# Three cross-attentions on one core's TensorE: fp32 products by head pairs in the wide one, products on each head's own 64 rows in the other two

**Trace summary.** The page is one execution under the profiler, slowest core; times in us unless marked ns, Lnnn a source line. Parts: engine busy times, 40 slices in busy tenths (PEclk is TensorE's granted clock), DMA queues, the critical chain, the costliest instruction groups (busy, mean ns, idle before and its releaser), DMA issues. The chain is left out here.

```text
span 762.8 us, 9860 instructions; the slowest of 8 cores (752.3 to 762.8 us)
## 1 busy us (share of the span) xinstructions
PE 544.8 (71%) x3803; PEld 268.3 (35%) x3827; DVE 364.8 (48%) x628; ACT 281.5 (37%) x382; POOL 160.0 (21%) x187
## 2 busy tenths in 40 slices
PE   4692379998489763469897999764843238899865
PEld 2471232332156541014454555461522122233222
DVE  3542278771333545434746551143834118677334
ACT  3230015768222334013455356241231110566842
POOL 3310000000323364000345366024121120000002
PEclk9997559999775787556999899966675655799975
DMA  4365200000250009970909000004026520000000
GB/s 98 51 72 62 36 1 1 1 1 2 61 137 1 22 11 122 120 91 16 115 1 120 11 2 1 2 0 106 2 60 82 70 38 1 1 1 1 1 1 7
DMA packets 25781, 29.17 MB, mean 38 GB/s; under 512 B 8306, under 2 KB 18194, under 8 KB 25730
## 3 DMA queue, kind: packets, MB, share of 16 engines
q1 hardware_dynamic: 25542, 28.34, 25.9%
q0 software_dynamic: 192, 0.20, 0.1%
HBM read 9.59 MB, written 0.13 MB: 13 GB/s over the span
## 5 line engine op out<-in xcount | busy, mean ns | idle before, releaser
L1524 DVE TENSOR_REDUCE mx<-ps 128x2 f32<-128x802 f32 (+1 forms) x158 | 126.3, 830 | 68.4 <-PE ps L1435 66.3
L1492 ACT ACTIVATE probs<-ps 128x1024 f32<-128x1024 f32 (+1 forms) x104 | 105.0, 1025 | 36.7 <-PE ps L1424 35.3
L1978 DVE TENSOR_REDUCE mx<-ps 128x2 f32<-128x802 f32 (+1 forms) x81 | 64.5, 815 | 73.6 <-PE ps L1848 72.3
L1435 PE MATMUL ps<-kt,qs 128*128 128x401 bf16 x256 | 82.3, 401 | 10.4 <-DVE mx L1524 6.5
L1848 PE MATMUL ps<-ka,qa 128*128 128x401 bf16 x128 | 43.1, 409 | 39.1 <-DMA ka<-k 22.2
L1930 ACT ACTIVATE probs<-ps 128x1024 f32<-128x1024 f32 (+1 forms) x52 | 52.6, 1023 | 49.7 <-PE ps L1838 44.7
L1424 PE MATMUL ps<-qs,kt 128*128 128x512 bf16 (+1 forms) x184 | 59.4, 395 | 12.6 <-ACT qs L1484 9.1
L1451 PE MATMUL ps<-probs,v 128*9 128x256 f32 (+1 forms) x832 | 65.1, 385 | 0.7 <-ACT probs L1492 0.4
L2021 POOL TENSOR_TENSOR q_pieces<-q_pieces,probs 128x1024 f32<-128x1024 f32 x20 | 48.4, 2421 | 30.9 <-ACT probs L1930 29.9
L1837 PE MATMUL ps<-qa,ka 128*128 128x256 bf16 (+1 forms) x208 | 51.4, 282 | 1.4 <-ACT qb L1921 1.2
L1838 PE MATMUL ps<-qb,kb 66*128 66x256 bf16 (+1 forms) x208 | 51.3, 282 | 0.0
(11 more groups left out here) (384 smaller groups left out, 851.6 us busy)
## 6 DMA issues: line engine op xcount, KB each, us to landing
ka<-k SPq DMA_DIRECT2D x16, 400.2 KB, 12.5
kt<-k SPq DMA_DIRECT2D x24, 200.1 KB
kb<-k SPq DMA_DIRECT2D x8, 400.2 KB, 14.5
kt<-pad_rows SPq DMA_DIRECT2D x4, 400.2 KB
li<-in_L_xattn_a_li_w SPq DMA_DIRECT2D x6, 256.0 KB, 4.7
qa<-q_pieces SPq DMA_DIRECT2D x4, 256.0 KB, 6.7
ctx_s<-in_ctx_t SPq DMA_DIRECT2D x2, 400.2 KB, 4.9
qs<-q_pieces SPq DMA_DIRECT2D x18, 32.0 KB
```

What stands on the lines that cost most here:

```text
L1435: ins = pe.matmul(bank(step, i)[:, 0:CH], qs[:, g, j, tok:tok + P], kt[:, g, lo:lo + CH], start=True, stop=True)
L1492: act.activation(pr[0:m, u % 3, :], pair[0:m].rearrange("p a n -> p (a n)"), ACT.Exp, scale=scale).then_inc(s_free, 1)
L1524: dve.tensor_reduce(mx[:, n % 2, i0:i0 + count], src, AX_X, ALU.max).then_inc(freed(step), 1)
L1978: dve.tensor_reduce(mx[:, n % 2, i0:i0 + count], src, AX_X, ALU.max).then_inc(freed(step), 1)
```

**Old kernel.**

| what | value |
|---|---|
| median of 3 runs | 762.06 us |
| the profiled execution's own time / its span (slowest core) | 764.6 / 762.8 us |
| TensorE matmul / VectorE / ScalarE / GpSimd busy | 544.8 / 364.8 / 281.5 / 160.0 us |
| split attention of layer 0, its 104 to 199 us | granted clock 0.50 to 116, then 0.99 |
| wide attention, its 280.7 to 494.2 us | 213.5 us |
| of it before the first score tile, to 342.1 us | 61.4 us, granted clock 0.65 then 0.50 |
| its 342.1 to 380 / 380 to 420 / 420 to 460 / 460 to 494.2 us | granted clock 0.82 / 0.93 / 0.95 / 0.98 |
| split attention of layer 3, its 660 to 741 us | granted clock 0.96 |

**Task.**

```python
# layer 1 (wide): D = 32, H = 16
q = jnp.einsum('bsc,hcd->bhsd', xn, wq)          # 256 queries
k = jnp.einsum('btc,hcd->bhtd', yn, wk)          # 1601 keys
v = jnp.einsum('btc,hcd->bhtd', yn, wv)
a = jax.nn.softmax(jnp.einsum('bhsd,bhtd->bhst', q, k) * D ** (-0.5), axis=-1)
o = jnp.einsum('bhst,bhtd->bhsd', a, v)
x_out = x + o.transpose(0, 2, 1, 3).reshape(..., H * D) @ li1_w + li1_b
# layers 0 and 3 (split): the same with D = 8, H = 16
```

**Patch.** In `split_cross`, a product of one head uses only that head's 64 rows of `kt` and `qs`; score tiles take two matmuls of 256 columns on the two row halves, into two banks, where one of 512 columns ran on 128 rows. In `wide_cross` the bf16 pieces, their cuts and their DMAs are gone: products are fp32 matmuls on the 32 rows that a head has in `qf` and `kf`. A step is two heads by two key tiles (56 steps); the matmuls of the maxima of the next two heads, which lie on the other rows, are issued between the score matmuls. The maximum is added by a third product of 2 rows, 512 columns. Score tiles turn in three single banks, maxima in two pairs of banks. The output projection runs after each head pair, and the division is done on its result.

```diff
 # split_cross, scores and maxima
-                            ins = pe.matmul(pair[0:m, i, :].rearrange("p (j n) -> p j n", j=2),
-                                            kt[:, g, P * t:P * t + m], qs[:, g, :, :], start=True, stop=True)
+                            for j in range(2):
+                                half = slice(CC * j, CC * j + CC)
+                                ins = pe.matmul(pair[0:m, j, S * i:S * i + S], kt[half, g, P * t:P * t + m],
+                                                qs[half, g, j, :], start=True, stop=True)
...
-                        ins = pe.matmul(bank(step, i)[:, 0:CH], qs[:, g, j, tok:tok + P], kt[:, g, lo:lo + CH],
+                        half = slice(CC * j, CC * j + CC)
+                        ins = pe.matmul(bank(step, i)[:, 0:CH], qs[half, g, j, tok:tok + P], kt[half, g, lo:lo + CH],
                                         start=True, stop=True)
 # wide_plan
+    for p in range(PAIRS - 1):
+        for i, T in enumerate((0, 0, 1, 2, 3, 3, 4, 5)):
+            maxes[p, T].append(("max", p + 1, i))
...
+    plan = [("bank", "qproj", 0)] + [("bank", "kproj", 0, c) for c in range(4)]
+    for i in range(8):
+        plan.append(("pair", "max", 0, i))
+        if i < 6:
+            plan.append(("bank", "vproj", i))
+    plan += [("cut", 0), ("bank", "neg", 0)]
+    for p in range(PAIRS):
+        for T in range(KSTEPS):
+            plan.append(("scores", p, T, tuple(maxes[p, T])))
...
+            if T == 1 and p:
+                plan.append(("pair", "turn", p - 1))
+            if T:
+                plan.append(("weigh", p, T - 1))
+            plan += [("bank",) + e for e in extra[p, T]]
+        if p + 1 < PAIRS:
+            plan.append(("bank", "neg", p + 1))
+        plan += [("weigh", p, KSTEPS - 1), ("take", p)]
 # wide_cross, TensorE
-                        for j in range(4):
-                            o = pair[0:m, j // 2, S * (j % 2):S * (j % 2) + S]
-                            pe.matmul(o, ka[:, n % WBUF, j, P * t:P * t + m], qa[:, j, n, :], start=True, stop=False)
-                            ins = pe.matmul(o, kb[0:66, n % WBUF, j, P * t:P * t + m], qb[0:66, j, n, :], start=False, stop=True)
...
+            def max_product(of, i):
+                tok, lo = item(of[2])
+                r, n = rows(of[1], i), of[1] // 2
+                return pe.matmul(two(of)[:, i, 0:CH], qf[r, n, tok:tok + P], kf[r, n, lo:lo + CH], start=True, stop=True)
...
+                    o = [bank(("scores", p, T, i)) for i in range(2)]
+                    wait_bank_reuse(pe, ("scores", p, T, 1))
...
+                    for at, t in enumerate(tiles):
+                        m = rows_in(t)
                         for i in range(2):
+                            pe.matmul(o[i][0:m, S * at:S * at + S], kf[rows(p, i), n, P * t:P * t + m], qf[rows(p, i), n, :],
+                                      start=(at == 0), stop=False)
+                        if at < len(items):
...
+                            wait_pair_reuse(pe, of)
+                            max_product(of, 0)
+                            max_product(of, 1).then_inc(pair_full, 1)
+                    m, wide = rows_in(tiles[0]), len(tiles)
+                    for i in range(2):
+                        r = slice(rows(p, i).start, rows(p, i).start + 2)
+                        shift = nq[r, p % 2, :].rearrange("p (a n) -> p a n", a=1).broadcast_to([2, wide, S])
+                        pe.matmul(o[i][0:m, 0:S * wide].rearrange("p (a n) -> p a n", a=wide), ones_b[r, 0:m], shift,
+                                  start=False, stop=True).then_inc(bank_full, 1)
 # ScalarE, per step
+                    for i in range(2):
+                        of = ("scores", p, T, i)
+                        wait_bank_full(act, of)
+                        act.activation(pr[0:m, s % RINGS, i, 0:wide], bank(of)[0:m, 0:wide], ACT.Exp,
+                                       scale=scale).then_inc(bank_free, 1)
```

More of the change, by code:

```diff
@@ L1565, in _, with tiles_of, rows_in @@
                     pool.tensor_tensor(out[:, :, :, :, 1], neg, out[:, :, :, :, 0], ALU.subtract).then_inc(cut, 1)
-WBUF = 3
-WLEAD = 7
+KSTEPS = (KT + 1) // 2
+PAIRS = H // 2
+RINGS = 4
+ADDED = (1, 3, 5)
+ADDS = len(ADDED)
 WCH = 4 * CH
-POOLED = [[t for t in range(KT - 1 if n + 1 < NG else KT // 2) if t % 3] for n in range(NG)]
-WLENGTH = dict(scores=1.0, weigh=0.9, qproj=1.0, kproj=1.0, vproj=1.0, neg=0.4)
+def tiles_of(T):
+    return range(2 * T, min(2 * T + 2, KT))
+def rows_in(t):
+    return min(P, LC - P * t)
@@ L1577, in wide_plan @@
 def wide_plan():
[L1582 to L1636, removed]
-    for step in plan:
[L1638 to L1648, removed]
@@ new lines, in wide_plan @@
+    extra[0, 3] += [("kproj", 1, 0)]
+    extra[0, 4] += [("kproj", 1, 1), ("kproj", 1, 2)]
+    extra[0, 5] += [("kproj", 1, 3)]
+    extra[1, 1] += [("qproj", 1)]
+    for n in (2, 3):
+        for c in range(4):
+            extra[2 * n - 2, c] += [("kproj", n, c)]
+    plan = [("bank", "qproj", 0)] + [("bank", "kproj", 0, c) for c in range(4)]
[4 more added lines that the diff above has]
+    plan += [("cut", 0), ("bank", "neg", 0)]
@@ new lines, in wide_plan @@
+    plan.append(("pair", "turn", PAIRS - 1))
+    banks, pairs = {}, {}
+    for step in plan:
+        if step[0] == "bank":
+            banks[step[1:]] = len(banks)
+        elif step[0] == "pair":
+            pairs[step[1:]] = len(pairs)
+        elif step[0] == "scores":
+            for i in range(2):
+                banks["scores", step[1], step[2], i] = len(banks)
+            for of in step[3]:
+                pairs[of] = len(pairs)
+    return plan, banks, pairs
+def wide_cross(nc, k, scale, ct, xt, wq, wk, wv, w1, xo):
+    plan, banks, pairs = wide_plan()
@@ L1697, in spair @@
[L1697 to L1722, removed]
-        def wait_sent(eng, n):
-            eng.wait_ge(ka_in[n % WBUF], 64 * (n // WBUF) + 64)
-            eng.wait_ge(kb_in[n % WBUF], 32 * (n // WBUF) + 32)
-        def wait_cut(eng, n, steps):
-            eng.wait_ge(k_cut[n % 2], 3 * (n // 2) + steps)
@@ L1733, in rows @@
-        def rows(j):
-            return slice(32 * j, 32 * j + 32)
-        def pooled_at(u):
-            if u < 0:
-                return 0
-            n, t = u // KT, u % KT
-            mine = len([p for p in POOLED[n] if p <= t])
-            if mine == 1 and t in POOLED[n]:
-                mine = 2
-            return sum(len(p) - 1 for p in POOLED[:n]) + max(mine - 1, 0)
+        qf, kf, v = sb("qf", [P, GT, S]), sb("kf", [P, GT, WCH]), sb("v", [P, KT, H * 32])
+        pr, acc = sb("probs", [P, RINGS, 2, 2 * S]), sb("probs_added", [P, 2, 2, 2 * S])
@@ new lines, in wide_cross, with bank, two, wait_bank_reuse @@
+        obank, lbank = k.ps[:, 7, 0:S], k.ps[:, 7, S:2 * S]
+        def bank(of):
+            return k.ps[:, banks[of] % 3, :]
+        def two(of):
+            return k.ps[:, 3 + 2 * (pairs[of] % 2):5 + 2 * (pairs[of] % 2), :]
+        def wait_bank_reuse(pe, of):
+            if banks[of] >= 3:
+                pe.wait_ge(bank_free, banks[of] - 2)
+        def wait_pair_reuse(pe, of):
+            if pairs[of] >= 2:
+                pe.wait_ge(pair_free, pairs[of] - 1)
+        def wait_bank_full(eng, of):
+            eng.wait_ge(bank_full, banks[of] + 1)
@@ L1747, in item, with wait_bank_free, rows, column @@
+        def wait_bank_free(eng, of):
+            eng.wait_ge(bank_free, banks[of] + 1)
+        def rows(p, i):
+            at = 32 * (2 * (p % 2) + i)
+            return slice(at, at + 32)
+        def column(p, T):
+            return p * KSTEPS + T
         def item(i):
-            return P * (i // 16), i // 4 % 4, min(CH * (i % 4), LC - CH)
+            return P * (i // 4), min(CH * (i % 4), LC - CH)
+        def adds_for(p, T):
+            return ADDS * p + sum(1 for a in ADDED if a <= max(T, 1))
@@ L1794, in _ @@
         @block.tensor
         def _(pe):
+            def max_product(of, i):
+                tok, lo = item(of[2])
+                r, n = rows(of[1], i), of[1] // 2
+                return pe.matmul(two(of)[:, i, 0:CH], qf[r, n, tok:tok + P], kf[r, n, lo:lo + CH], start=True, stop=True)
             for step in plan:
                 kind = step[0]
-                if kind == "fill":
-                    kind, of = step[1], step[1:]
-                    pair = spair(of)
-                    wait(pe, s_free, slot[of] - 1)
+                if kind == "bank":
+                    of = step[1:]
+                    kind = of[0]
+                    wait_bank_reuse(pe, of)
@@ L1803, in _ @@
                     if kind == "qproj":
-                        for a in range(GT):
-                            ins = pe.matmul(pair[:, a // 2, S * (a % 2):S * (a % 2) + S], wq[:, P * a:P * a + P], xt[:, 0:S],
-                                            start=True, stop=True)
+                        for i in range(2):
+                            a = 2 * of[1] + i
```

(187 more changed lines are left out.)

282 lines of the change are left out of this document (28 added, 254 removed).

**After the run.** The kernel now needs 3.2% more time.

The changed kernel takes 786.19 us (median of 4 runs, 783.96 to 790.02) against 761.74 us before: ratio 1.0317, 95% interval 1.0279 to 1.0355. It is slower by about 24 us, where 730 us was forecast. The profiled execution's span is 784.3 us on its slowest core, 762.8 us before, and the mean granted clock of the eight cores is 0.734 to 0.755 (0.778 to 0.795 before).

What follows compares the result with a forecast made beforehand. TensorE was taken to pace all three attentions, except at the wide stage's start. 762 - 30 (that start) + 1 (wide loop) - 12 (split attentions) = 721 us, plus 9 us for lost clock: 730 us, 8 times in 10 between 698 and 768 us.

Steps and rivals of the forecast that it cites:

- The start of the wide stage: Wide attention before its first score tile: without cuts and DMAs about 31 us instead of 61.4 us, 30 us saved.
- The price of a step at full clock: Wide loop: about 1.9 us of TensorE plus 0.2 us lost waiting, 2.1 us a step.
- two fp32 rounds: Score matmuls of a wide-loop step, with the maxima beside them on other rows: 0.86 us at full clock.
- The clock of the loop: Wide loop priced at full clock: 56 steps at 2.1 us plus some 35 us, 153 us against 152 us.
- a slow first head pair: Wide attention: counted with projections and output products in some 35 us added to the 118 us of steps.
- lost clock: Whole kernel: 9 us added to the sum of 721 us for less dense TensorE work.
- the strongest way to the other side: Wide loop stays at half clock: steps about 3.6 us, loop some 235 us, kernel about 800 us; slower overall had 0.19.
- The split attentions: Row halves overlap and halve score and maxima products: 6 us saved in each stage, 12 us in all.
- The loop step: Split attentions, loop of 83 us with 52 steps: 1.45 us likely instead of 1.60 us a step.

**Why the prediction was wrong.**

**The main cause.** The changed kernel is slower (786.2 against 761.7 us) because TensorE is granted 1.2 instead of 2.4 GHz in much of the wide attention's loop. By the windows of its profile about 121 of the 220 us from 305 to 525 us are at half clock (47 us of the first head pair, 140 x 2 x 0.15 = 42 us of the next six, 32 us of the last); before the change the same sum gives 25 of 152 us. As TensorE is the bound, half of the difference, 48 us, is my estimate of what it cost. That is most of the 71.5 us that the loop grew; 11.7 us are waits at the borders between head pairs, and some 12 us are left as work that the new loop has more. That the clock is the lever is shown by runs: the same kernel with 13 unused pairs of products beside its last head pair took 780.3 us, and with such products in every free place 777.4 us, both faster for doing more.

**The second cause, not foreseen.** At six of the seven head-pair borders TensorE waited 1.95 us for GpSimd, whose order put a 2.35 us sum ahead of the cut of the maxima. With that sum one step earlier the kernel took 760.7 us, 25 us less: 11.7 us of waits, and some 14 us of clock that had fallen after them (these are part of the 48 us). With the early sums and unused products beside the first and the last head pair it took 739.4 us. There the wide stage is 212.4 us long, against 259.1 us in the changed kernel and 214.9 us before. So with the clock up for most of the loop, the wide change neither gains nor loses much, and the gain of that kernel is about that of the split attentions.

**The start of the wide stage: right.** The forecast was 31 us instead of 61.4 us once the bf16 pieces and their DMAs are gone, at clock 0.50. Measured: 35.5 us at 0.50 instead of 62.8 us, 27.3 us saved instead of 30.

**The price of a step at full clock: about right, partly by luck.** A step is two heads by two key tiles. Forecast 2.1 us, measured 2.12 us in a step without sums of probabilities and with one pair of maxima, and 2.3 to 2.6 us in steps with sums or with two pairs of maxima. But the terms named in the forecast (two fp32 rounds 0.86, the maximum 0.21, the values 0.43, the sums 0.25 us) add up to 1.75 us and not to the 1.9 us used. In the step of 2.12 us the two rounds took 0.96 us, the maximum 0.32 us and the values with the wait behind them 0.83 us: each term was too small, and the rounding up covered it. That the maxima run beside the scores held. The Trainium skill, "TensorEngine Tiling (Array Packing)", section Key Properties, says that different tiles of the array can run matmuls in parallel; this trace agrees, the 256-column scores starting at 442.55 us and the 401-column maxima at 442.56 us.

**The clock of the loop: wrong, and this is the step that failed.** The forecast took 56 steps at 2.1 us and 35 us for projections, output products and a slow first head pair, "153 us against 152 us now", and gave 9 us for lost clock. The loop with its end took 223.6 us. What failed is the premise of full clock after a slow first pair, and with it the term of 9 us: the clock cost about 48 us more than before, and the waits at the borders, 11.7 us, were in no term. The work was priced about right: in the kernel with early sums and products at the ends only, six head pairs in a row at 1.00 took 18.7 us each, which makes 150 us for eight (an estimate). So the 35 us were used up by projections and output products, and nothing was left in them for the slow first pair, which took 44.6 us (304.3 to 348.9 us) at 0.50. The profile before had warned: 32-row fp32 products in the self-attention ran back to back at 0.50. I had priced that as the strongest way to the other side (loop 235 us, kernel 800 us) and gave slower a chance of 0.19; the measured time lies closer to it than to the forecast. The chance was set too low for a mechanism already seen in the same kernel's trace.

**The split attentions: right way, too small.** Forecast 12 us for both; with that part alone the kernel took 744.6 us, ratio 0.9752, about 19 us less. The loop step was forecast at 1.45 us; from the first write of the maxima to the last copy of the weighted values it is 74.9 us for 52 steps in layer 0, 1.44 us (83.0 us before), and 73.2 us in layer 3 (83.4 us before). So the step was right, but the product of 0.15 us and twice 52 steps is 16 us and not 12; the two loops gave 18.3 us, and the maxima ahead of them, which were not counted, another 3.4 us. The forecast also said that VectorE and ScalarE wait for TensorE about as long as they work. That holds in the wide attention (ScalarE 48.5 us of work, 45.6 us of waiting), not in the split ones (VectorE 95.7 and 56.4 us, ScalarE 96.8 and 35.5 us).

**What stays open.** The runs do not tell which property of the products the clock follows: rows in use, the number of matmuls in flight at a time, the 2-row product of 512 columns for the maximum, or the fp32 projections on 64 rows. The 14 us of clock and the 12 us of additional work are remainders of sums, not measured by a run of their own. Even with early sums and added products the first head pair ran at 0.50 for 31 us. I did not try filling the start of the stage.

**What to carry to other kernels.**

When a dense bf16 product is replaced by products on a quarter of the rows, price the steps at both clocks, and look in the kernel's own trace for a stage of the same shape: its granted clock is the better guess. Put nothing long on a helper engine ahead of a short operation that TensorE waits for at a phase border: moving one 2.35 us sum was worth 25 us. If rows idle and the clock is at half, work on the idle rows may pay for itself (786.2 to 780.3 us here); where the clock is already full, it is only cost (754.1 against 739.4 us).

**What the runs showed of the hardware.**

- A busy TensorE is not enough for full clock. In the changed kernel it had matmuls in flight for 16.00 of 16 us (336 to 352 us) and for 16.00 of 16 us (376 to 392 us), and the granted clock was 0.50 in both. The Trainium skill, "TensorE: Matmul & The Clock Gate", section What's actually happening, says that a monitor of how busy TensorE has been sets its clock, and that the throttled state is the default; the two levels and the fall after idle borders agree with that, but here busy time as the profile counts it does not settle the level, and added products on other rows do move it (from 0.50 to 0.98 in the last head pair).
- After a wait of 1.95 us at a border the clock fell (0.61 from 372 to 376 us, 0.65 from 452 to 456 us) and came back after about 2 to 20 us. Without these waits it held at 1.00 for 92 us over five borders. A wait was not needed for a fall: in the kernel with early sums the clock went from 1.00 to 0.50 in the last head pair while TensorE was busy for 16.00 of 16 us (472 to 488 us).
- Cores of one run differ: the same loop was granted 0.79 on core 0 and 0.72 on core 4 (305 to 529 us), and their spans were 762.4 and 777.7 us.
